# A gated cross-attention and mixture-of-experts layer on one core: TensorE's loop over the routed tiles written out, the first tiles reordered, a separate buffer for the last step

## The diff under test

TensorE's loop over routed steps 1 to 38 becomes 38 copies of its body. Two table values are read for a step instead of four, and they are read one step ahead, between the second and the third part of the up product. At the start of the kernel, TensorE multiplies constant tiles before and behind its first product; the four tiles of x are turned with only the values of tiles 0 and 1 among them, those of tiles 2 and 3 come behind the first queries; the first context transfer is two halves; ScalarE takes the product of the head weights before it normalises. At the end, the last step's inner layer gets buffers and a result bank of its own, and it is turned after two of the six chunks of the step before's down product instead of behind it. Not shown: the plan of the banks, in which the new order is repeated; the two gate loads that ScalarE issues later; a host-side transpose of `wh`; the table with one row fewer; and VectorE's low part of the first z tile, moved within one step.

```diff
@@ sync, scalar (attention)
-        load_ctx(0)
+        for half, done in ((0, first_half), (1, ctx_in[0])):
+            sp.dma_start(ctxT(0)[:, :, half * S:(half + 1) * S],
+                         io["ctxT"].rearrange("(h p) n -> p h n", p=P)[:, :, half * S:(half + 1) * S]).then_inc(done, 16)
...
+        act.wait_ge(ww_done, HEADS)
+        nc.scalar.activation(wwT[0][:, :, :], S_bank[0][:, :].rearrange("p (h d) -> p h d", h=HEADS),
+                             ACT.Copy).then_inc(ww_hi, 1)
         normalise(0)
         normalise(1)
         turned_high(0)
         normalise(2)
         turned_high(1)
-        act.wait_ge(ww_done, HEADS)
-        nc.scalar.activation(wwT[0][:, :, :], S_bank[0][:, :].rearrange("p (h d) -> p h d", h=HEADS),
-                             ACT.Copy).then_inc(ww_hi, 1)
@@ tensor (attention)
+        def keep_busy(times):
+            for _ in range(times):
+                nc.tensor.matmul(S_bank[3][:, 0:P], ones[:, :], ones[:, :], start=True, stop=True)
+
+        pe.wait_ge(ones_set, 2)
+        keep_busy(8)
         pe.wait_ge(whT_in, 16)
...
+        keep_busy(7)
         pe.wait_ge(ident_in, 16)
-        for i in range(4):
+        turn_xn(0)
+        pe.wait_ge(wh_in, 16)
+        values(0)
+        for i in range(1, 4):
+            bank_free(("T", i))
             turn_xn(i)
-        pe.wait_ge(wh_in, 16)
-        for i in range(4):
-            bank_free(("V", i))
-            values(i)
+        bank_free(("V", 1))
+        values(1)
         pe.wait_ge(ww_ready, 1)
         for c in range(CHUNKS):
             for h in range(HEADS):
                 bank_free(("Q", c, h))
                 query(c, h)
+            if c == 0:
+                for i in range(2, 4):
+                    bank_free(("V", i))
+                    values(i)
@@ vector (attention)
-        x_moments(0)
-        x_moments(1)
-        x_moments(2)
-        turned_low(0)
-        x_moments(3)
-        turned_low(1)
+        for i in range(4):
+            x_moments(i)
         dve.wait_ge(ww_hi, 1)
...
-        turned_low(2)
-        turned_low(3)
-        for i in range(4):
+        turned_low(0)
+        take_values(0)
+        for i in range(1, 4):
+            turned_low(i)
+        for i in range(1, 4):
             take_values(i)
@@ route_and_feed_forward
+    hT_last = [sb("hT_last_hi", [P, HC + 1, P], AT_KEEP + 2848, F32R), sb("hT_last_lo", [P, HC, P], AT_XN, F32R)]
...
+    def hT_of(s):
+        return hT_last if isinstance(s, int) and s == STEPS - 1 else hT
+
+    def down_bank_of(s):
+        return rank_bank if isinstance(s, int) and s == STEPS - 1 else down_bank
@@ tensor (route_and_feed_forward)
-        with pe.Fori(1, ROUTED - 1) as r:
-            buf = pe.value_load(parity[0:1, bass.ds(r, 1)], min_val=0, max_val=1)
-            buf_before = pe.value_load(parity[0:1, bass.ds(r - 1, 1)], min_val=0, max_val=1)
-            need_up = pe.value_load(needs[0:1, 0, bass.ds(r, 1)], min_val=NU, max_val=NP * E)
-            need_down = pe.value_load(needs[0:1, 1, bass.ds(r - 1, 1)], min_val=NP, max_val=NP * E)
+        def of_tile(r):
+            return (pe.value_load(parity[0:1, r:r + 1], min_val=0, max_val=1),
+                    pe.value_load(needs[0:1, r:r + 1], min_val=NU, max_val=NP * E))
+
+        before, this = of_tile(0), of_tile(1)
+        for r in range(1, ROUTED - 1):
             s = r + FIRST
-            pe.wait_ge(split, need_up)
+            pe.wait_ge(split, this[1])
             pe.wait_ge(x_lo, s + 1)
-            up(s, 0, buf)
-            up(s, 1, buf)
-            up(s, 2, buf)
-            pe.wait_ge(split, need_down)
-            down(s - 1, buf_before, out_ready, r)
+            up(s, 0, this[0])
+            up(s, 1, this[0])
+            following = of_tile(r + 1) if r + 1 < ROUTED - 1 else None
+            up(s, 2, this[0])
+            pe.wait_ge(split, before[1] + NP - NU)
+            down(s - 1, before[0], out_ready, r)
+            before, this = this, following
...
-            turn_h(s - 1)
             if s < STEPS:
+                turn_h(s - 1)
                 up(s, 1, buf)
                 up(s, 2, buf)
...
+            elif s == STEPS - 1:
+                down(s - 1, 1, down_taken, FIRST + m - 1, end=2)
+                turn_h(s)
+                down(s - 1, 1, None, 0, first=2)
             else:
-                down(s - 1, 1, down_taken, FIRST + m - 1)
+                down(s - 1, 1, None, 0)
@@ vector (route_and_feed_forward)
+            if s == STEPS - 1:
+                h_low(s)
             i = shared_tile[s - 1]
             dve.wait_ge(down_done, s)
```

More of the change, by code:

```diff
@@ L221, in attention @@
     x_again = [sem(f"x_again{q}") for q in range(ROWS)]
-    ctx_in = [sem(f"ctx_in{q}") for q in range(2)]
+    ctx_in, first_half = [sem(f"ctx_in{q}") for q in range(2)], sem("first_half")
     whT_in, wh_in, mask_in, wg_in, wo_in = sem("whT_in"), sem("wh_in"), sem("mask_in"), sem("wg_in"), sem("wo_in")
@@ L236, in attention @@
     logits_done = keep["logits_done"]
-    plan = [("T", i) for i in range(4)] + [("V", i) for i in range(4)]
+    plan = [("T", 0), ("V", 0), ("T", 1), ("T", 2), ("T", 3), ("V", 1)]
     for c in range(CHUNKS):
         plan += [("Q", c, h) for h in range(HEADS)]
+        plan += [("V", 2), ("V", 3)] if c == 0 else []
         for j in range(4):
@@ L363, in scalar @@
         act.dma_start(whT[:, :, :], io["whT"]).then_inc(whT_in, 16)
-        act.dma_start(wh[:, :, :], io["wh"].rearrange("h d e -> d h e")).then_inc(wh_in, 16)
-        act.dma_start(keep["gates"][:, 0:1], io["g_xattn"].to_broadcast([P, 1])).then_inc(gate_in, 16)
-        act.dma_start(keep["gates"][:, 1:2], io["g_ffn"].to_broadcast([P, 1])).then_inc(gate_in, 16)
+        act.dma_start(wh[:, :, :], io["wh"]).then_inc(wh_in, 16)
         def normalise(i):
@@ L406, in scalar @@
             if c == 0:
+                for q, name in enumerate(("g_xattn", "g_ffn")):
+                    act.dma_start(keep["gates"][:, q:q + 1], io[name].to_broadcast([P, 1])).then_inc(gate_in, 16)
                 act.wait_ge(wg_in, 16)
@@ L473, in values @@
             c = i // 4
-            pe.wait_ge(ctx_in[c % 2], 16 * (c // 2 + 1))
+            if i < 2:
+                pe.wait_ge(first_half, 16)
+            else:
+                pe.wait_ge(ctx_in[c % 2], 16 * (c // 2 + 1))
             for h in range(HEADS):
@@ L708, in vector, with turned_z_low @@
                                                ALU.subtract, ALU.mult).then_inc(o_taken, 1)
-            i = t - 1
-            if 0 <= i < TILES:
+            def turned_z_low(i):
                 dve.wait_ge(zT_hi, i + 1)
@@ L713, in vector @@
                                         ALU.subtract).then_inc(zT_ready, 1)
+            if 2 <= t < TILES + 1:
+                turned_z_low(t - 1)
             if t < TILES:
@@ L720, in vector @@
                 nc.vector.tensor_tensor(gate[:, t, :], gate[:, t, :], Y[:, :], ALU.mult).then_inc(z_ready, 1)
+            if t == 1:
+                turned_z_low(0)
             if t == 8:
@@ L760, in route_and_feed_forward @@
     parity = sb("parity", [P, ROUTED], AT_Z + 6944, I32)
-    needs = sb("needs", [P, 2, ROUTED], AT_Z + 7104, I32)
+    needs = sb("needs", [P, ROUTED], AT_Z + 7104, I32)
     free_at = sb("free_at", [P, 2, E - 1], AT_Z + 7424, I32)
@@ L914, in h_high @@
             act.wait_ge(h_turned, s + 1)
-            if not isinstance(s, int) or s:
+            if hT_of(s) is hT and (not isinstance(s, int) or s):
                 act.wait_ge(down_done, s)
-            nc.scalar.activation(hT[0][:, :, :], hturn, ACT.Copy).then_inc(h_hi, 1)
+            nc.scalar.activation(hT_of(s)[0][:, :, :], hturn, ACT.Copy).then_inc(h_hi, 1)
         def iteration(s, up=True, turn=True, down=True, routed_down=False, loop=None):
@@ L1007, in turn_h, with down @@
             mm.then_inc(h_turned, 1)
[L1009 to L1013, removed]
+        def down(s, buf, taken, n_taken, first=0, end=HC + 1):
+            if first == 0:
+                pe.wait_ge(h_lo, 2 * s + 2)
+                if taken is not None:
+                    pe.wait_ge(taken, n_taken)
+            high, low = hT_of(s)
+            bank = down_bank_of(s)
+            for j in range(first, min(end, HC)):
                 for g, (a, b) in enumerate(PARTS):
-                    nc.tensor.matmul(down_bank[:, :], hT[a][:, j, :], moving(b, buf, DOWN_AT + j * D, D),
+                    nc.tensor.matmul(bank[:, :], (high, low)[a][:, j, :], moving(b, buf, DOWN_AT + j * D, D),
                                      start=(j == 0 and g == 0), stop=False)
-            mm = nc.tensor.matmul(down_bank[:, :], hT[0][:, HC, :], moving(0, buf, DOWN_AT + HC * D, D), start=False,
-                                  stop=True)
-            mm.then_inc(down_done, 1)
+            if end == HC + 1:
+                mm = nc.tensor.matmul(bank[:, :], high[:, HC, :], moving(0, buf, DOWN_AT + HC * D, D), start=False,
```

(38 more changed lines are left out.)

## What the kernel has to compute

```python
# x, ctx: 8 x 256 rows of 512
x = x + tanh(g_xattn) * xattn(layernorm(x), ctx)
x = x + tanh(g_ffn) * ffn(layernorm(x))

def xattn(x, ctx):                 # 4 heads of 128
    Q, K, V = x @ Wh, ctx @ Wh, ctx @ Wh           # per head
    A = max(|sum over batch of (Q K^T / sqrt(128) * decay)|, 1)
    Y = groupnorm-like(A @ V) * gamma + beta
    return (relu(x @ wg) * Y) @ wo

def ffn(x):                        # inner size 682, 8 experts, 2 of them for each row
    shared = (silu(x @ sw1.T) * (x @ sw3.T)) @ sw2.T
    gates = normalised top 2 of softmax(x @ wr.T)
    routed = sum over experts of gate * ((silu(x @ ew1.T) * (x @ ew3.T)) @ ew2.T)
    return shared + routed
```

## Baseline

| | us |
|---|---|
| time, median of 3 runs (866.21 to 867.78) | 867.53 |
| the profiled execution's own time | 866.45 |
| its span | 864.6 |
| TensorE matmuls busy in it | 837.9 (97%) |
| TensorE weight loads (overlap the matmuls) | 730.1 (84%) |
| VectorE busy | 624.4 (72%) |
| GpSimd busy | 372.4 (43%) |
| ScalarE busy | 261.9 (30%) |

### Its profile

How to read it: one execution, slowest core, us unless ns; L and a number is a source line. 1 busy time by engine, 2 the same in 40 slices (tenths; PEclk the granted TensorE clock), 3 DMA queues, 4 the chain that set the end, 5 groups by cost and what they waited for, 6 DMA issues and landing times.

```text
span 864.6 us, 15087 instructions
## 1 busy us (share of the span) xinstructions
PE 837.9 (97%) x4238; PEld 730.1 (84%) x4239; DVE 624.4 (72%) x1381; ACT 261.9 (30%) x585; POOL 372.4 (43%) x463
## 2 busy tenths in 40 slices
PE   6999999999999999999999999999999999999997
PEld 5888889988888887888888888888888888888886
DVE  5453688886675548788888888888888888853783
ACT  4454423334433321222222222222222222222221
POOL 2011022232036549393943939394490770003560
PEclk9999999999999999999999999999999999999998
DMA  8982413322439936263632626363362431114581
GB/s 326 395 339 62 130 36 120 101 91 80 136 120 319 314 112 175 72 189 92 181 112 81 187 82 192 91 180 110 93 185 69 119 108 45 40 50 134 167 290 67
DMA packets 89170, 125.18 MB, mean 145 GB/s; under 512 B 10416, under 2 KB 40752, under 8 KB 89136
## 3 DMA queue, kind: packets, MB, share of 16 engines
q1 hardware_dynamic: 43312, 78.52, 29.5%
q10 hardware_dynamic: 40704, 29.44, 10.6%
q0 software_dynamic: 5120, 16.78, 5.7%
HBM read 87.48 MB, written 37.22 MB: 144 GB/s over the span
## 4 chain that ended last, share of the span: by engine, by line
PE 86%; POOL 7%; DVE 3%; issue 2%; DMA 1%; ACT 1%; ACTq 0%; POOLq 0%; DVEq 0%
PE bank L160 42%; PE bank L1015 19%; PE bank L580 5%; POOL w L853 4%; PE bank L490 4%; PE pair L513 3%; POOL w L843 2%; PE bank L499 2%; PE bank L476 1%; PE pair L490 1%; PE bank L1017 1%; PE pair L1006 1%; PE bank L602 1%; PE bank L483 1%; DMA xg<-xn_rows 1%
## 5 line engine op out<-in xcount | busy, mean ns | idle before, releaser
L160 PE MATMUL bank<-w,xT_hi 128*128 (+2 forms) x1320 | 299.4, 368 | 0.0
L160 PEld LDWEIGHTS bank<-w,xT_hi 128*128 128x128 f32 x1320 | 248.7, 188 | 24.0
L1096 DVE STREAM_TRANSPOSE pair<-hid 32x192 f32<-32x192 f32 x608 | 236.4, 389 | 7.7
L160 PE MATMUL bank<-w,xT_lo 128*128 (+2 forms) x660 | 167.3, 375 | 10.6 <-issue 8.8
L1015 PE MATMUL bank<-w,hT_hi 128*128 (+1 forms) x550 | 173.3, 396 | 0.0
L853 POOL TENSOR_TENSOR w<-places,w 128x512 fp32r<-128x512 f32 (+1 forms) x136 | 172.6, 1271 | 0.7
L953 ACT ACTIVATE hid<-bank 128x228 f32<-128x228 f32 x165 | 59.5, 361 | 323.0 <-DVE pair L1096 131.0
L160 PEld LDWEIGHTS bank<-w,xT_lo 128*128 128x128 f32 x660 | 120.8, 188 | 32.2 <-issue 20.4
L1088 DVE TENSOR_TENSOR hid<-hid,bank 128x228 f32<-128x228 f32 x165 | 63.0, 383 | 105.2 <-ACT hid L953 104.5
L843 POOL CAST w<-places 128x512 fp32r<-128x512 f32 (+1 forms) x128 | 75.9, 600 | 144.4 <-POOLq L879 129.5
L1015 PEld LDWEIGHTS bank<-w,hT_hi 128*128 128x128 f32 x550 | 104.1, 189 | 22.7
(11 more groups left out here) (165 smaller groups left out, 929.1 us busy)
## 6 DMA issues: line engine op xcount, KB each, us to landing
places<-in_w_up SPq DMA_DIRECT2D x100, 256.0 KB, 3.0
places<-in_w_down SPq DMA_DIRECT2D x60, 256.0 KB, 2.9
slot_rows<-zeros SPq DMA_DIRECT2D x13, 768.0 KB, 11.9
xg<-slot_rows ACTq DMA_DIRECT2D x156, 64.0 KB
routed_rows<-out_sb ACTq DMA_DIRECT2D x39, 256.0 KB, 2.5
x_landing<-in_x SPq DMA_DIRECT2D x16, 256.0 KB, 7.7
places<-in_ctxT SPq DMA_DIRECT2D x4, 1024.0 KB, 12.0
places<-in_x SPq DMA_DIRECT2D x16, 256.0 KB, 2.8
```

What stands on the lines that cost most here:

```text
L160: mm = nc.tensor.matmul(keep["banks"][c][:, 0:n], xT[a][:, k, :], moving, start=(g == 0 and k == 0), stop=(g == 2 and k == KD - 1))
L1096: last = nc.vector.transpose(hturn[b * Q:(b + 1) * Q, :, a * Q:(a + 1) * Q], hid[a * Q:(a + 1) * Q, HT:].rearrange("p (k n) -> p k n", n=P ...
```

## Forecast, written ahead of the run

The prediction took TensorE to bound the kernel nearly everywhere. Its terms, 14 us for the loop, 3.5 us at the end and 2 us at the start, sum to 19.5 us: 848 us, range 843 to 857.

## On the chip

Faster: a run takes 2.4% less time than it did.

| | before, us | after, us |
|---|---|---|
| time, median (lowest to highest) | 866.98 (866.21 to 867.78) | 845.82 (845.41 to 846.31) |
| the profiled execution's own time | 866.45 | 846.31 |
| its span | 864.6 | 844.5 |
| TensorE matmuls busy | 837.9 (97%) | 833.9 (99%) |

The ratio is 0.9756, with a 95% interval of 0.9739 to 0.9773: faster, as forecast, and inside the forecast's range. The median before is of four runs, one more than in the table ahead of the prediction.

A forecast was written before the change was run, and what follows sets the result against it.

The forecast's parts named there:

- The loop: Routed steps on TensorE: written out, every step takes 11.14 us; 18 long ones save 0.85 us each, 15.3 us, taken as 14.
- the prediction's own way to a slower time: Written-out routed steps: table reads or program fetch stall every step, 38 stalls of 0.85 us, 879 us; slower 0.04.
- The table reads behind the second up part: Routed steps: the two table reads behind the second up product should be hidden by queued matmuls; no size given.
- VectorE as the next limit: Routed steps: VectorE's inner-layer chain still leaves TensorE some 0.7 us in a short step, so should not become the limit.
- The end: Last down product: the 2.02 us wait goes and the product takes about 3.8 instead of 5.5 us; together 3.5 us.
- The start: Kernel's start: half the values move behind the first queries and run at full clock; turned tiles may come later; 2 us.

## Afterwards

### Why the prediction was right

The forecast was 848 us (843 to 857); measured were 845.82 us, and the main part came from where it was sought. That the sum lies so near is in part luck: against the profiles the loop was put 1.4 us too low and 1.3 us for a z tile were left out, the start was put some 2 us too high, and 1.6 us of the end hung on the clock.

**The loop: right in size, half right in cause.** The prediction read an alternation of 11.99 and 11.14 us in the routed steps and said that 18 long steps would save 0.85 us each, 15.3 us; it then took 14. The trace after gives 15.36 us over 36 steps (417.00 against 401.64 us), three quarters of the 20.1 us between the spans. It placed the idle stretch "behind the loop's jump", and that is where it lies, but the jump by itself is not why. The main cause of the gain is that TensorE's sequencer no longer makes four table reads between handing out one down product and the next up product. Each read costs it some 0.75 us, and they stood behind a wait for VectorE, so that 5.1 us passed from that release to the next up product. In every second step VectorE's lead of 0.7 us and the 3.7 us of the down product covered only 4.4 us of them. With the jump kept and two of the four reads moved between two parts of the up product, the kernel took 849.81 us and the same 36 steps 401.65 us: all of the loop's gain, without writing anything out. Written out, with no jump but eight reads at the head of each step, it took 899.54 us, and 12.6 us a step: the prediction's own way to a slower time, reads that stall every step, at twice the number of reads. Not shown is that the reads had to be moved once the loop was written out. The jump's 0.41 us and the running index of the reads fall away with the loop, and four reads with a fixed address at the head would make 1.46 + 4 x 0.65 + 0.2 = 4.3 us, an estimate from the pieces in these traces, about the 4.4 us that are covered; no run has this form.

**The table reads behind the second up part: right.** They were said to be hidden by queued matmuls; after the change TensorE has no wait of that kind. One of the two reads even takes longer there (median 577 ns, 297 at the head), at no cost. The Trainium skill, page Advanced Engine Details and Errata, section Sequencer Loop, says that the sequencer pushes engine instructions into a queue and executes a control instruction in its own ucode. The trace agrees: with matmuls queued the reads cost TensorE nothing, and where the queued work did not cover them it stood idle, in 18 stretches of the kernel before.

**VectorE as the next limit: right.** Some 0.7 us were left to it in a short step, and in the loop no wait of TensorE for it appears behind the first step.

**The end: right, 3.5 us forecast.** The last stretch fell from 8.22 to 3.77 us, less 0.65 us that the turn now takes inside the step before: 3.8 us. But 1.6 us of it rest on the clock, which in that profile of before stood at 1.2 instead of 2.4 GHz for a part of the stretch (0.81 granted on the mean from 852 to 861 us). It did not fall in the 2.02 us wait, as the prediction has it, but behind it: 1.00 granted from 852 to 856 us, 0.57 from 856 to 860 us. In the kernel with only two reads moved the same wait of 2.02 us stands and the granted clock stayed at 1.00. So the reordering itself is worth some 2.2 us, and the rest only where the clock falls.

**The start: wrong, 2 us forecast.** This is the term that was mis-sized. The prediction saw half of the values move off the path to the queries and run at full clock behind them, and it warned that the turned tiles may come later and that the values wait for the context. The clock did as forecast: from 10 to 20 us it is 0.83 of full speed on the mean in the profile before, at 1.2 GHz for a part, where TensorE had begun at 5.28 us, and 1.00 in the profile after, where it began with the constant products at 1.49 us. What was warned of came too: in the profile after, TensorE waits 1.86 us for the first half of the context and 1.04 and 0.61 us for VectorE's low parts of turned tiles, against 2.41 us for ScalarE's tiles before. On balance the first query does come 1.92 us earlier (16.16 against 18.08 us), but the scores only 0.14 us earlier (20.81 against 20.95 us), since the other values (1.8 us) now stand between the two. With the old start put back the kernel took 845.93 us: the whole start is worth nothing that the times show, and which of its edits won or lost is not separated.

**What the prediction left out.** VectorE's low part of the first z tile was moved behind the second tile's gate, and TensorE's 1.06 us wait for that gate went. Locally that is 1.27 us (8.52 against 7.25 us between the first and third turns); the time with it put back was 846.36 us, 0.5 us more, within the spread.

### What to carry to other kernels

Where a loop's idle stretch has no releaser, look at what the sequencer itself does there: count the time from the last wait that it stands in to the next instruction that it hands out, and compare that with the work still queued. Reads of tables into registers belong ahead of a wait or in the midst of queued work; moving two of them did here all that writing out 37 steps did in the loop. A gain at the very start should be followed to the next common landmark, and over more than one execution, before it is counted.

### What the runs showed of the hardware

- A table read by TensorE's sequencer took 0.30 us itself and some 0.75 us with the register work and the address of a running index around it (0.65 us with a fixed address); the jump's own record had a median of 215 ns. The Trainium skill, Advanced Engine Details and Errata, section Control Flow Timing, gives about 108 ns for a compare-and-branch; measured here it was twice that.
- The same 2.02 us wait at the end was followed by a lower clock in the profile of the kernel before (0.81 granted over 9 us) and by the full clock in that of the kernel with only two reads moved (1.00). The Trainium skill, TensorE: Matmul & The Clock Gate, Part 1, calls the number of slow matmuls at the start of a kernel variable from run to run. These two profiles show a difference of that kind at a kernel's end.
- Stretches that the sequencer caused were put down to GpSimd in 3 cases before and in 15 of 37 with eight reads at the head, with about the same mean length as those that named no releaser (1.2 us with eight reads, 0.6 us before).
